# Edge stage of a graph network: ScalarE clears the second block's PSUM bank, and VectorE weighs rows ahead of the sums by head in three of four steps

**Profiler page.** One profiled execution on the slowest core, in us unless ns is written; L12 is line 12 of the kernel. 1 busy time (PEld: TensorE's weight loads), 2 busy tenths in 40 slices (PEclk: granted clock), 3 DMA queues, 4 the chain that ended last, 5 costly groups with the idle time before them and its releaser, 6 DMA issues. The chain is left out here.

```text
span 6779.6 us, 96638 instructions
## 1 busy us (share of the span) xinstructions
PE 6110.9 (90%) x25596; PEld 4168.6 (61%) x25596; DVE 4593.5 (68%) x8670; ACT 3511.4 (52%) x8139; POOL 2692.2 (40%) x3024
## 2 busy tenths in 40 slices
PE   2798999998998799999899889999998978999999
PEld 1595666665668566666566676666665655666666
DVE  3558999995555699999745559999994542332323
ACT  0266777774224577777522357777772222222223
POOL 2417777771001577777400137777760000000000
PEclk9899999998999899999899989999998998999999
DMA  4288878773006887777510388878771011000000
GB/s 102 86 282 253 235 235 234 237 236 106 31 31 210 259 235 234 235 236 235 172 36 31 115 285 235 236 235 235 235 215 59 31 31 32 25 12 25 25 25 19
DMA packets 609757, 1020.91 MB, mean 151 GB/s; under 512 B 113447, under 2 KB 442499, under 8 KB 609379
## 3 DMA queue, kind: packets, MB, share of 16 engines
q0 software_dynamic: 207120, 674.60, 33.2%
q1 hardware_dynamic: 396115, 341.29, 16.8%
q10 hardware_dynamic: 6144, 0.73, 0.1%
HBM read 855.76 MB, written 160.59 MB: 150 GB/s over the span
## 5 line engine op out<-in xcount | busy, mean ns | idle before, releaser
L977 POOL DMA_INDIRECT arena<-scratch_rows,idx_key x2496 | 2359.8, 945 | 912.8 <-issue 666.2
L1064 PE MATMUL psum<-table,arena 128*128 x4992 | 1317.2, 388 | 85.8 <-ACT arena L994 68.1
L1064 PEld LDWEIGHTS psum<-table,arena 128*128 128x128 f32 x4992 | 948.4, 193 | 239.4 <-issue 92.5
L1080 PE MATMUL psum<-arena 128*128 128x264 f32 x2496 | 820.3, 411 | 185.6 <-issue 151.2
L388 POOL TENSOR_TENSOR arena<-arena 128x4 f32<-128x4 f32 x117 | 23.3, 199 | 2333.7 <-DVE arena L360 2333.7
L1084 PE MATMUL psum<-arena 128*128 128x264 f32 x2496 | 903.9, 445 | 0.0
L1014 ACT COPY table<-psum 128x264 f32 x1248 | 463.2, 371 | 716.3 <-PE psum L1084 714.4
L1151 DVE TENSOR_TENSOR arena<-psum,arena 128x1024 f32<-128x1024 f32 x624 | 751.6, 1205 | 80.2 <-DMA arena<-scratch_rows,idx_key 54.4
L1001 ACT ACTIVATE arena<-iota_row,keycol 128x128 bf16<-128x128 f32 x2496 | 796.7, 393 | 0.0
L1166 DVE TENSOR_TENSOR arena<-psum,arena 128x1024 f32<-128x1024 f32 x624 | 754.7, 1210 | 2.8 <-ACT psum L1019 2.8
L1157 DVE TENSOR_REDUCE arena<-arena 128x32 f32<-128x1024 f32 x624 | 751.6, 1204 | 0.4
(11 more groups left out here) (221 smaller groups left out, 8135.0 us busy)
## 6 DMA issues: line engine op xcount, KB each, us to landing
scratch_rows<-arena SPq DMA_DIRECT2D x294, 384.0 KB, 3.0
arena<-scratch_keyrow SPq DMA_DIRECT2D x624, 128.0 KB, 4.5
arena<-scratch_rows,idx_key POOLq DMA_INDIRECT x2496, 4.3
scratch_state<-arena SPq DMA_DIRECT2D x52, 512.0 KB, 4.1
arena<-scratch_state SPq DMA_DIRECT2D x52, 512.0 KB, 3.8
arena<-scratch_state POOLq DMA_DIRECT2D x147, 128.0 KB, 3.3
arena<-scratch_masks SPq DMA_DIRECT2D x156, 96.0 KB
arena<-in_L_ffn_W SPq DMA_DIRECT2D x6, 2048.0 KB, 12.9
```

The source lines that it names most:

```text
L977: pool.indirect_dma_start(out=slots(n)[:, q, 0:KV], out_offset=None, in_=dram.rows, in_offset=bass.IndirectOffsetOnAxis(ap=k.idx_key[:, m: ...
L1064: t = pe.matmul(k.psum[:, 2 * (n % 2) + q // 2, (q % 2) * D:(q % 2 + 1) * D], pick_t[n % 2][:, q, :], k.queries[:, ds(blocks[q], 1), :].re ...
L1080: pe.matmul(k.psum[:, A_BANK + pair, 0:RW], pick[n % 2][:, 2 * pair, :], rows[:, 0], start=True, stop=True)
```

**Starting point.**

- median of 3 runs: 6773.18 us (6771.54 to 6774.21)
- profiled execution: 6781.22 us, its span 6779.6 us
- PE (TensorE) busy: 6110.9 us, 90%
- DVE (VectorE) busy: 4593.5 us, 68%
- ACT (ScalarE) busy: 3511.4 us, 52%
- POOL (GpSimd) busy: 2692.2 us, 40%

**Reference program.**

```python
Q = _typed_transform(xh, W_Q[l], node_type)
K = _typed_transform(xh, W_K[l], node_type)
V = _typed_transform(xh, W_V[l], node_type)
q_dst = Q[dst]
kt = _typed_transform(K[src], W_E[l], edge_type)
scores = jnp.sum(q_dst * kt, axis=-1) / scale
scores = scores * mu[l].T[edge_type]
m = jax.ops.segment_max(scores, dst, num_segments=N)
m = jnp.maximum(m, -1000000000.0)
e = jnp.exp(scores - m[dst])
s = jax.ops.segment_sum(e, dst, num_segments=N)
w = e / (s[dst] + 1e-10)
agg = jax.ops.segment_sum(V[src] * w[..., None], dst, num_segments=N)
```

**Change tried.** On TensorE the product of zeros into `B_BANK` goes, and a wait for ScalarE (`emptied`) stands in its place; ScalarE copies zeros into the bank once at the start and after each `carry`, behind a wait for that copy. On VectorE `weigh` of the next older step moves ahead of `reduce` in the steps whose number `old + 1` isn't a multiple of four; in the fourth, where the weights of a new block of sixteen visits are needed, it stays behind it.

```diff
--- before.py
+++ after.py
@@ -925,7 +925,7 @@
 
     names = "away apart pick_t expanded multiplied reduced weighed picked summed added carried cleared weights_in " \
         "turned scanned spread chain_in chained handed masked entered joined most most_t less weights written " \
-        "gap diag spread_gap decay rescaled " + \
+        "gap diag spread_gap decay rescaled emptied " + \
         " ".join([f"kv{j}" for j in range(RING)] + [f"cols{j}" for j in range(4)] + [f"window{j}" for j in range(3)])
     with stage(nc, "edges", names, True) as (block, s):
         s_kv, s_cols = [s[f"kv{j}"] for j in range(RING)], [s[f"cols{j}"] for j in range(4)]
@@ -1009,10 +1009,15 @@
                 act.activation(pick[n % 2].rearrange("p v s -> p (v s)"), apart.rearrange("p v s -> p (v s)"), ACT.Relu,
                                bias=k.ones[:, 0:1], scale=-1.0).then_inc(s["picked"], 1)
 
+            def empty():
+                act.copy(k.psum[:, B_BANK, 0:RW], k.zeros[:, :]).then_inc(s["emptied"], 1)
+
             def carry(p, block):
                 act.wait_ge(s["summed"], p + 1)
                 act.copy(k.sums[:, 1:, :][:, ds(block, 1), :].rearrange("p a n -> p (a n)"),
                          k.psum[:, B_BANK, 0:RW]).then_inc(s["carried"], 1)
+                act.wait_ge(s["carried"], p + 1)
+                empty()
 
             def exponents(c):
                 act.wait_ge(s["less"], c + 1)
@@ -1078,9 +1084,7 @@
                     pe.wait_ge(s["added"], p - 1)
                 rows = slots(n)[:, 2 * pair:2 * pair + 2, D:KV + H]
                 pe.matmul(k.psum[:, A_BANK + pair, 0:RW], pick[n % 2][:, 2 * pair, :], rows[:, 0], start=True, stop=True)
-                if p:
-                    pe.wait_ge(s["carried"], p)
-                pe.matmul(k.psum[:, B_BANK, 0:RW], k.zeros[0:1, 0:P], k.zeros[0:1, :], start=True, stop=True)
+                pe.wait_ge(s["emptied"], p + 1)
                 pe.matmul(k.psum[:, ds(bank, 1), 0:RW].rearrange("p a n -> p (a n)"), pick[n % 2][:, 2 * pair + 1, :],
                           rows[:, 1], start=False, stop=True, skip_group_check=True).then_inc(s["summed"], 1)
 
@@ -1296,6 +1300,8 @@
                     enter_visits(c)
                 if has and at == 2 and c:
                     make_diag(c)
+                if 0 <= old + 1 < NQ and (old + 1) % 4:
+                    weigh(old + 1)
                 if n < NQ:
                     reduce(n)
                 if has and at == 0:
@@ -1304,7 +1310,7 @@
                     join(c)
                     join_back(c)
                     measure_gap(c)
-                if 0 <= old + 1 < NQ:
+                if 0 <= old + 1 < NQ and (old + 1) % 4 == 0:
                     weigh(old + 1)
             add(V // 2 - 1, blocks[1])
             dve.wait_ge(s["carried"], V // 2)
```

**Forecast.** VectorE was taken to set the pace, GpSimd close behind. Waits won, about 73 us, less 25 given back made some 48 us; the forecast was 6,728 us, range 6,690 to 6,790.

**After the run.** Change in run time: -0.34%.

The changed kernel takes 6749.85 us (median of 8 runs, 6746.51 to 6755.24) against 6773.19 us (8 runs, 6769.22 to 6775.81): the ratio is 0.9966, 95% interval 0.9957 to 0.9976, so 0.34% or 23 us faster. The profiled execution has a span of 6745.8 us against 6779.6 us.

What follows compares the result with a forecast made beforehand.

Steps and rivals of the forecast that it cites:

- VectorE sets the pace, GpSimd close behind: Steady edge stage: VectorE is busy 386.05 of 400 us, TensorE 378.01, ScalarE 311.25; GpSimd about 777 of 800 us.
- The waits to be won are 18.1 us in 800, 73 us in all: VectorE's waits for TensorE: 9.8 us for the sums, 8.3 for the heads' rows in 800; about 73 us in all.
- Moving the weighing ahead lets TensorE start the sums 1.2 us sooner and ends both waits: On VectorE, weighing before the reduction starts TensorE's sums 1.20 us sooner in three of four steps, ending both waits.
- The clear on TensorE counts only where VectorE waits for it: TensorE's 282 ns clear before each second matmul pair: with 22 us idle in 400, removal gains only at VectorE's waits.
- Given back: about 25 us, because the maximum's chain comes later: Later reduction delays the maximum's chain; VectorE or TensorE may wait 0.1 to 0.2 us, about 25 us over 156 blocks.
- ScalarE's clear costs 0.42 us with its wait, 131 us in 800, and fits: ScalarE's second copy takes some 0.42 us with its wait; 311 take 131 of its 169 us of waiting, 5% left.
- The strongest way to slower: ScalarE carries late, TensorE waits for the emptied bank: ScalarE's late carry delays TensorE, then VectorE: 0.13 us more a step makes about 6,850 us; slower had chance 0.16.

**Why the prediction was right in its direction and too high in its gain.**

The prediction gave 6,728 us, 45 us less than before (its terms add up to 48 less); measured were 6,750 us, 23 us less, within its range, which also held the time before. **The main cause of the outcome:** the product of zeros left TensorE's chain, which ended VectorE's two waits for TensorE, for the sums and for the heads' rows (18.1 us in 800, 0.46 us in a block of four steps); the clear that ScalarE does instead made its exponent of the decay late, and VectorE waits for that before it rescales the sums, once a block: 14.1 us in 800, 0.36 us a block. What is left is the gain: a block takes 20.45 us instead of 20.58. With only 8 of 264 columns cleared by ScalarE (the rest of the bank is left uncleared) the new wait falls to 0.3 us in 800, a block to 20.02 us, and the time to 0.9855 of the kernel before (the change itself: 0.9966).

That the time fell at all as forecast is partly luck: the waits went for another reason than the one given, and what was given back came from another engine.

- *VectorE sets the pace, GpSimd close behind.* Right. In the kernel before VectorE was busy for 772.0 us in 800 and waited for TensorE for 18.1, and once no wait is left the block ends at 20.02 us, where 16 gathers of 1.25 us make 20.00.
- *The waits to be won are 18.1 us in 800, 73 us in all.* Right in size: both were gone.
- *Moving the weighing ahead lets TensorE start the sums 1.2 us sooner and ends both waits.* Wrong; this step failed. With the order alone the kernel took 0.9989 of the time before and a block 20.59 us. Weighing first makes the reduction 1.2 us late, and TensorE, whose program has the products for the scores, the tiles' ends and the maxima ahead of the next sums, holds for them: 44 us in 800 where it had idled 38 us in front of the sums. VectorE's wait for the sums went, that for the heads' rows grew from 8.3 to 12.8 us, and its busy time from 772.0 to 777.3 us. It is the clear leaving TensorE that ends the waits: with ScalarE's clear alone and the old order both were gone, and the time was 0.9975 of that before.
- *The clear on TensorE counts only where VectorE waits for it.* Right, but it was given too little weight: the wait was 0.21 us in one step of a block and 0.26 us in another, no longer than the clear (0.28 us).
- *Given back: about 25 us, because the maximum's chain comes later.* Mis-sized and misplaced. With the order alone there is such a term, 4.5 us more of waiting for the heads' rows in 800, some 18 us in all. In the changed kernel TensorE does wait for that chain (89.7 us in 800: 38.3 for the maxima, 26.9 for the ends, 24.5 for the scores), but VectorE waits for none of it. Given back were 54.3 us in all, at the rescaling. 73 less 54 is 19, beside 23 measured.
- *ScalarE's clear costs 0.42 us with its wait, 131 us in 800, and fits.* The cost was near: ScalarE's busy time rose from 622.4 to 748.4 us in 800, 0.40 us for each of 313 clears, and each put the next operation off by 0.45 us. It did fit as a sum, with 32.7 us of idle time left out of 169.1. The conclusion failed: a sum that fits doesn't put each result in time. ScalarE's idle time lay in front of its copies, where it waited for TensorE's sums. From the last such copy to the end of the exponent it worked without a break, 4.27 us before the change and, with two clears more, 5.25 us after it; the exponent had ended 0.35 us ahead of VectorE's multiplication, the last operation before the rescaling, and now ended 0.28 us behind it (the blocks shown). With the exponent moved ahead of two operations on the one-hot columns, ScalarE as full as ever (746.9 us in 800), that wait was gone and the blocks at full TensorE clock took 20.02 us.
- *The strongest way to slower: ScalarE carries late, TensorE waits for the emptied bank.* ScalarE was late, but not there: in 600 to 1400 us TensorE never waits for the clear.

The Trainium skill, "ScalarE: Activation LUTs", in "Step-by-step: what each stage is for", gives 0.833 ns for each element of a lane, whatever the function. The trace agrees: ScalarE's clear took 383 ns at 264 columns and 168 ns at 8, so 0.84 ns a column and 161 ns that don't depend on the columns.

**What to carry to other kernels.**

An engine that waits is not free: before work is moved to it, list its results that others wait for, and follow each back to the last place where the engine idles: work put behind that place makes the result late, however much idle time lies in front of it. Here 169 us of idle time in 800 took 126 us of new work, and one small exponent gave back 54 of the 73 us won in all. Put the short operation that another engine waits for ahead of the long ones that it doesn't wait for, and look at who waits for those: here TensorE's waits for them doubled, from 23.8 to 46.2 us in 800. A reordering that starts one chain earlier starts another later, and an engine whose program has the later one first waits for it: test the two halves of such a change apart.

**What the runs showed of the hardware.**

In the run with the exponent moved forward, TensorE's granted clock fell to 0.53, near the lower of its two levels, for about 3.5 us in 10 of the 38 blocks between 600 and 1400 us, in stretches every third, and these blocks took 21.4 us instead of 20.0. Ahead of the fall looked at closely TensorE had idled 0.90 us, 0.71 us and, right before it, 0.64 us. The changed kernel, in a block after 1497 us, has idle times of 0.98, 0.71 and 0.67 us at the same places and kept a granted clock of 1.00 there, so the length of such idle times alone does not tell when the clock falls; what does stayed open. The Trainium skill, "TensorE: Matmul & The Clock Gate", in "A second HAM failure mode: psum-queue depth-cycling", tells of a kernel whose clock swings between its two levels because TensorE idles briefly and often; the falling clock here agrees with it, the steady one of the changed kernel shows that it need not come to that.

The gather of 128 rows took 945 to 947 ns on GpSimd in every kernel, and with 0.305 us of issue between two a start every 1.25 us where it waited for nothing else. Sixteen of these make 20.00 us; the kernels without VectorE's waits took 20.02 us a block, and as VectorE was as full by then, the runs don't tell which of the two held them there.
